# Attention and FFN over 32 images on one core: one order table for all engines, FFN weights made an iteration earlier, and the first score pass's distances added by VectorE with its maximum

**Profiler page.** How to read it: one execution, slowest core, us unless ns; L and a number is a source line. 1 busy time by engine, 2 the same in 40 slices (tenths; PEclk the granted TensorE clock), 3 DMA queues, 4 the chain that set the end, 5 groups by cost and what they waited for, 6 DMA issues and landing times.

```text
span 1972.4 us, 51589 instructions
## 1 busy us (share of the span) xinstructions
PE 1764.0 (89%) x15606; PEld 1386.2 (70%) x15606; DVE 1251.6 (63%) x2688; ACT 1132.8 (57%) x2665; POOL 864.8 (44%) x768
## 2 busy tenths in 40 slices
PE   3679999999999999999999999999999999999985
PEld 2457777777777777777777777777777777777764
DVE  4467666666676666666666666666666666666641
ACT  1256665556665565666566666655566655666551
POOL 5754444344444433444434344443444544334312
PEclk9599999999999999999999999999999999999998
DMA  4122222221222222122222212222212222221210
GB/s 115 54 63 63 77 81 79 77 69 56 71 78 77 83 68 75 49 77 83 75 81 68 70 58 75 81 79 77 69 57 70 78 77 83 69 74 49 71 37 14
DMA packets 169074, 138.44 MB, mean 70 GB/s; under 512 B 29673, under 2 KB 160283, under 8 KB 169019
## 3 DMA queue, kind: packets, MB, share of 16 engines
q1 hardware_dynamic: 169040, 138.00, 21.8%
HBM read 22.73 MB, written 10.91 MB: 17 GB/s over the span
## 4 chain that ended last, share of the span: by engine, by line
PE 48%; DVE 17%; issue 14%; ACT 10%; POOL 10%; DVEq 1%; ACTq 0%; POOLq 0%; DMA 0%; SPq 0%
PE bank L1107 26%; PE slot L1058 10%; PE bank L1079 6%; DVE row_max L819 5%; ACT probsT L656 4%; PE slot L1060 3%; POOL act_T_low L491 3%; DVE stats L824 2%; DVE x2T_low L813 2%; PE bank L1099 2%; ACT x L692 2%; POOL var_eps L477 2%; POOL rstd L480 2%; ACT o_normT_high L624 1%; ACT relu_T L687 1%
## 5 line engine op out<-in xcount | busy, mean ns | idle before, releaser
L819 DVE TENSOR_REDUCE row_max<-slot 128x2 f32<-128x666 f32 (+1 forms) x768 | 630.5, 844 | 247.5 <-PE slot L1060 247.4
L656 ACT ACTIVATE probsT<-slot 128x333 f32<-128x333 f32 (+1 forms) x1536 | 580.0, 444 | 304.1 <-PE slot L1060 301.2
L1060 PEld LDWEIGHTS slot<-diagonal,ident_bf 128*128 128x128 bf16 (+1 forms) x3072 | 324.0, 105 | 124.5
L1060 PE MATMUL slot<-diagonal,ident_bf 128*128 128x128 bf16 (+1 forms) x3072 | 406.5, 213 | 0.0
L1058 PE MATMUL slot<-k_aug,q_aug 105*128 105x333 bf16 (+1 forms) x1536 | 353.6, 312 | 49.7 <-ACT probsT L656 37.6
L1058 PE MATMUL slot<-q_aug,k_aug 108*128 108x333 bf16 (+1 forms) x1536 | 350.8, 310 | 4.0 <-DVE row_max L819 4.0
L491 POOL TENSOR_TENSOR act_T_low<-relu_T,act_T_high 128x666 fp32r<-128x666 f32 x128 | 206.1, 1611 | 281.4 <-DVE act_T_high L949 188.3
L1079 PE MATMUL bank<-probsT,v_sb 128*32 128x333 f32 (+1 forms) x3072 | 242.2, 447 | 1.5 <-DVE w1T_low L789 1.1
L1107 PE MATMUL bank<-w2T,act_T_high 128*128 128x256 f32 (+1 forms) x768 | 196.6, 294 | 19.0 <-POOL act_T_low L491 18.4
L517 POOL TENSOR_TENSOR qk<-qk,qk_parts 128x666 f32<-128x666 f32 x64 | 93.5, 1461 | 267.6 <-DVE qk_parts L912 260.7
L565 POOL TENSOR_TENSOR x<-x,h_mid 128x768 f32<-128x768 f32 x32 | 58.1, 1815 | 307.6 <-DVE x L876 307.6
(11 more groups left out here) (127 smaller groups left out, 3324.9 us busy)
## 6 DMA issues: line engine op xcount, KB each, us to landing
q_aug<-qk_parts SPq DMA_DIRECT2D x768, 41.6 KB, 2.2
k_aug<-qk_parts SPq DMA_DIRECT2D x768, 41.6 KB, 2.2
v_sb<-v_next SPq DMA_DIRECT2D x32, 768.0 KB, 4.1
h_old<-h_bias SPq DMA_DIRECT2D x32, 384.0 KB, 2.7
imgA<-x_dram SPq DMA_DIRECT2D x32, 256.0 KB, 3.9
out_dram<-x SPq DMA_DIRECT2D x32, 256.0 KB
imgB<-x_dram SPq DMA_DIRECT2D x32, 128.0 KB, 3.6
imgB<-x_dram SPq DMA_DIRECT2D x32, 112.0 KB, 2.8
```

Source lines behind the costliest of these rows:

```text
L656: last = act.activation(probsT[0:rows(t), h % RING, t, :], slot[k][0:rows(t), i, 0:S], ACT.Exp, scale=slope(h))
L819: dve.tensor_reduce(row_max[0:rows(t), (p // 2) % 2, t, 2 * (p % 2):2 * (p % 2) + 2], slot[k][0:rows(t), :, 0:S], AX.X, ALU.max).then_inc( ...
L1060: last = pe.matmul(slot[k][0:rows(t), i, here], ident_bf[0:rows(t), 0:rows(t)], diagonal[0:rows(t), int(what == "exp"), 0:rows(t)], start= ...
```

**Timings so far.**

| | before |
|---|---|
| time, median of 3 | 1974.67 us (1974.3 to 1974.96) |
| the profiled execution | 1974.18 us, span 1972.4 us |
| TensorE matmul busy | 1764.0 us (89%), 15606 instructions |
| VectorE busy | 1251.6 us (63%), 2688 instructions |
| ScalarE busy | 1132.8 us (57%), 2665 instructions |
| GpSimd busy | 864.8 us (44%), 768 instructions |

**Task.**

```python
# per image: x (256 x 256), txt (77 x 256); 32 images
out = conv2x2(x, KERNEL=[[1, 0], [0, -1]], [[0, -1], [1, 0]])       # padding at the right and below
h = clip(sum(abs(out)), 0, 1)                                      # 256 rows of 256
h = concatenate([h, txt], axis=1)                                  # S = 333 rows, D = 256

def attn(x):                                                       # 16 heads of 16
    q, k, v = split(x @ W_qkv.T + b_qkv)
    scores = einsum('bhqd,bhkd->bhqk', q, k) / sqrt(16)
    bias = -slopes[:, None, None] * abs(pos[None, :] - pos[:, None])
    probs = softmax(scores + bias[None], axis=-1)
    return (probs @ v) @ W_out.T + b_out

def bitlinear(x, w_latent):
    scale = clip(mean(abs(w_latent), axis=1), 1e-5, None)
    w = clip(round(w_latent / scale), -1, 1)                       # ternary weights
    return x @ (w * scale).T

def ffn(x):                                                        # hidden 1024, rank 16
    h = bitlinear(x, w_fc) + gate * (x @ v.T @ fast_b.T @ u.T)
    r = maximum(h, 0)
    return bitlinear(r * r, w_proj)

h = h + attn(layernorm(h))
h = h + ffn(layernorm(h))
```

**Modification.**

- One table ORDER gives each step's order for all engines: the score units (0, 1, 2) stand among the general products, and names with a star are work without a bank of its own on VectorE or ScalarE. The assignment of products to the two banks is written out.
- A max unit has two matmuls over 96 rows instead of two over 105 to 108 rows and two distance matmuls. VectorE adds the distances from a table `dist` in SBUF and takes the maximum in one operation for each head, which writes the sum back over the scores in PSUM.
- The FFN's weights are made in iteration -1, and VectorE rounds them, not GpSimd. `relu_T` holds all eight chunks instead of four. Two small operations of each layer norm and some setup memsets go from GpSimd to VectorE.

```diff
+BW = S + 2 * P
...
-GENERAL = {
-    0: [("xt0", "next"), ("pv3", "prev"), ("y2", "late")],
-    1: [("xt1", "next"), ("otok3", "prev")],
...
-}
-WEIGHTS = {0: ["low_bv"], 1: ["low01"], 2: ["low23"], 3: ["low45"], 4: ["low67"],
-           6: ["w1t0"], 7: ["w1t1"], 8: ["w1t2"], 9: ["w1t3"], 11: ["scale2"],
-           14: ["w2t0", "w2t1"], 15: ["w2t2", "w2t3"]}
-SQUARE_STEPS = {10: 0, 11: 2, 12: 4, 13: 6}
...
+ORDER = {
+    0: [0, "pv3", "xt0", 1, "xt1", 2, "mt1", "low_bv"],
+    1: [0, 1, "otok3", "y2", 2],
+    2: [0, 1, "ont1", "qk0", 2],
+    3: [0, 1, "proj0", "*scales1", "*tern0", "*split", 2],
+    4: [0, 1, "*wo", "qk1", "proj1", "*high0", "mt2", "low01", 2, "*norm2"],
+    5: [0, "*middle0", "pv0", 1, 2],
+    6: [0, "qk2", "*normalize2", "qk3", "*tern2", "otok0", 1, "*tern1", 2],
+    7: [0, "v01", 1, "x2t0", 2, "*split", "*high1", "low23", "x2t1"],
+    8: [0, "low45", "*edges", 1, 2, "*tern3", "pv1", "ffn0", "mt3"],
+    9: [0, 1, 2, "*middle1", "ffn1"],
+    10: [0, 1, "ffn2", "low67", "otok1", "w1t0", 2, "*square0", "w1t1", "ffn3"],
...
+    15: [0, 1, 2, "*split", "y1", "w2t2", "otok2", "w2t3", "*normalize1"],
 }
...
-            ("load", it < B - 2), ("weights", it == 0))
+            ("load", it < B - 2), ("weights", it == -1))
...
-        relu_T = sb("relu_T", [P, 4, S])
+        relu_T = sb("relu_T", [P, NM, S])
...
             def make_rstd(k, n):
 
-                wait_alone(pool, moments_done[k], n + 1)
-                pool.tensor_scalar(var_eps[:, k, :], moments[:, k, :, 1], EPS, None, ALU.add)
-                pool.tensor_scalar(neg_mean[:, k, :], moments[:, k, :, 0], -1.0, None, ALU.mult).then_inc(eps_added[k], 1)
                 wait_alone(pool, eps_added[k], n + 1)
...
-            def ternary(dst, below, w, half, i):
-
-                pool.tensor_scalar(below, w[:, i, :], half[:, 1, i:i + 1], None, ALU.is_lt)
-                pool.tensor_scalar(dst, w[:, i, :], half[:, 0, i:i + 1], None, ALU.is_gt).then_inc(ternary_step, 1)
...
-                return pool.tensor_tensor(dst, dst, below, ALU.subtract).then_inc(ternary_step, 1)
...
+                dve.tensor_scalar(diagonal[:, :], steps_f[:, 2 * P:3 * P], 0.0, 2.0, ALU.min, ALU.mult)
+                step(dve.tensor_scalar(dist[:, :], steps_f, -1.0, None, ALU.mult))
+                step(dve.tensor_tensor(dist[:, :], steps_f, dist[:, :], ALU.min))
...
+            def ternary(w, half, out, i, below):
+
+                step(dve.tensor_scalar(below, w[:, i, :], half[:, 1, i:i + 1], None, ALU.is_lt))
+                step(dve.scalar_tensor_tensor(out=w[:, i, :], in0=w[:, i, :], scalar=half[:, 0, i:i + 1], in1=below,
+                                              op0=ALU.is_gt, op1=ALU.subtract))
...
                 wait_alone(dve, scored[k], slot_uses_max(n, p, second) + 1)
-                dve.tensor_reduce(row_max[0:rows(t), (p // 2) % 2, t, 2 * (p % 2):2 * (p % 2) + 2],
-                                  slot[k][0:rows(t), :, 0:S], AX.X, ALU.max).then_inc(emptied[k], 1)
+                for i in range(2):
+                    at = 2 * (p % 2) + i
+                    last = dve.tensor_tensor_reduce(slot[k][0:rows(t), i, 0:S], slot[k][0:rows(t), i, 0:S],
+                                                    dist[0:rows(t), (2 - t) * P:(2 - t) * P + S], 1.0, -3.0e38, ALU.add,
+                                                    ALU.max, row_max[0:rows(t), (p // 2) % 2, t, at:at + 1])
+                last.then_inc(emptied[k], 1)
...
+                wait_alone(dve, moments_done[k], n + 1)
+                dve.tensor_scalar(var_eps[:, k, :], moments[:, k, :, 1], EPS, None, ALU.add)
+                dve.tensor_scalar(neg_mean[:, k, :], moments[:, k, :, 0], -1.0, None, ALU.mult).then_inc(eps_added[k], 1)
...
                     if what == "max":
-                        lhs, rhs = q_aug[0:KLIN, h, here], k_aug[0:KLIN, h, :]
+                        lhs, rhs = q_aug[0:KPROD, h, here], k_aug[0:KPROD, h, :]
                     else:
                         lhs, rhs = k_aug[0:KMAX, h, here], q_aug[0:KMAX, h, :]
-                    pe.matmul(slot[k][0:rows(t), i, 0:S], lhs, rhs, start=True, stop=False)
-                for i in range(2):
+                    last = pe.matmul(slot[k][0:rows(t), i, 0:S], lhs, rhs, start=True, stop=(what == "max"))
+                for i in range(2 if what == "exp" else 0):
                     last = pe.matmul(slot[k][0:rows(t), i, here], ident_bf[0:rows(t), 0:rows(t)],
-                                     diagonal[0:rows(t), int(what == "exp"), 0:rows(t)], start=False, stop=True)
+                                     diagonal[0:rows(t), 0:rows(t)], start=False, stop=True)
                 last.then_inc(scored[k], 1)
...
             def body(it):
                 for s in range(STEPS):
-                    for unit in UNITS[s % 2]:
-                        scores(it, s // 2, s % 2, *unit)
-                    for name, part in GENERAL[s]:
-                        if has(part, it):
+                    for name in ORDER[s]:
+                        if name in (0, 1, 2):
+                            scores(it, s // 2, s % 2, *UNITS[s % 2][name])
+                        elif name in BANK_OF and has(part_of(name), it):
                             general(name, it)
```

More of the change, by code:

```diff
@@ L66 @@
-WEIGHTS = {0: ["low_bv"], 1: ["low01"], 2: ["low23"], 3: ["low45"], 4: ["low67"],
-           6: ["w1t0"], 7: ["w1t1"], 8: ["w1t2"], 9: ["w1t3"], 11: ["scale2"],
-           14: ["w2t0", "w2t1"], 15: ["w2t2", "w2t3"]}
-SQUARE_STEPS = {10: 0, 11: 2, 12: 4, 13: 6}
-USES = [use for s in range(STEPS) for use in GENERAL[s] + [(name, "weights") for name in WEIGHTS.get(s, ())]]
+ORDER = {
[17 rows of a table added]
+}
+PART_OF = dict(xt="next", mt="own", qk="next", v="next", pv="own", otok="own", ont="own", proj="prev", x2t="prev",
+               ffn="prev", y="prev")
@@ new lines @@
+ROUNDED = {"*round2": 2, "*round6": 6}
+PREPARE = ["*scales1", "*tern0", "*tern1", "*tern2", "*tern3", "*wo", "*scales2", "*proj0", "*proj1"]
+SQUARES = {"*square0": 0, "*square2": 2, "*square4": 4, "*square6": 6}
+PART_OF.update(pv3="prev", otok3="prev", ont1="prev", mt0="next", y2="late")
+BANK_OF = {name: k for k, names in enumerate((
+    "xt0 otok3 mt1 ont1 qk1 proj0 mt2 qk3 x2t0 ffn1 pv1 mt3 otok1 v2 ffn5 ffn7 pv2 otok2 y0 low_bv low01 low45 low67 w1t2 scale2 w1t3 w2t2".split(),
+    "pv3 y2 xt1 qk0 proj1 qk2 pv0 otok0 v01 x2t1 ffn0 ffn2 ffn3 ffn4 ffn6 ont0 mt0 y1 low23 w1t0 w1t1 w2t0 w2t1 w2t3".split(),
+)) for name in names}
@@ L72, with part_of, kind_of @@
+PART_OF.update(low_bv="weights", low="weights", w1t="weights", scale="weights", w2t="weights")
+def part_of(name):
+    return PART_OF[name] if name in PART_OF else PART_OF[name.rstrip("0123456789")]
+def kind_of(name):
+    return (name[:-1], int(name[-1])) if name[-1].isdigit() else (name, 0)
+USES = [use for s in range(STEPS) for use in [(name, part_of(name)) for name in ORDER[s] if name in BANK_OF]]
 BANKS = 2
-EVERY = [name for name, part in USES if part != "weights"]
-ONCE = [name for name, part in USES if part == "weights"]
@@ L565, in body @@
                     pool.tensor_tensor(y_sb[:, :, :], y_sb[:, :, :], h_mid[:, :, :], ALU.add).then_inc(y_summed, 1)
-                if has("weights", it):
-                    ternary_fc((4, 5, 6, 7))
+                if has("load", it):
+                    differences(it + 2)
                 if has("next", it):
@@ L588, in body @@
                     low_part(nxt, 1)
-                if has("weights", it):
-                    ternary_proj()
                 if has("prev", it):
[L592 to L596, removed]
+                    low_squares(it, 0)
+                    low_squares(it, 2)
+                    low_squares(it, 4)
+                    low_squares(it, 6)
                 if has("load", it):
@@ L665, in take_general @@
                     take_maxima(name, it, n)
+                if kind == "w1t":
+                    take_wait(act, name, it)
+                    act.activation(w1T[0][:, n // 2, 4 * P * (n % 2):4 * P * (n % 2 + 1)], bank[BANK_OF[name]][:, :],
+                                   ACT.Copy).then_inc(w1T_high, 1)
+                if kind == "w2t":
+                    take(name, it, w2T[:, 2 * n:2 * n + 2, :].rearrange("p m d -> p (m d)"))
                 if kind == "xt":
@@ L674, in take_general @@
                 if kind == "ffn" and n % 2 == 0:
-                    if not (isinstance(it, int) and it == 1 and n < 4):
-                        wait_alone(act, squares_ready, (it - 1) * 4 + n // 2 - 1)
-                    take(name, it, relu_T[:, n % 4, :], func=ACT.Relu)
+                    if not (isinstance(it, int) and it == 1):
+                        wait_alone(act, squares_ready, (it - 1) * 4)
+                    take(name, it, relu_T[:, n, :], func=ACT.Relu)
             def square(it, m):
@@ L799, in prepare_proj, with take_low_rank @@
                     last.then_inc(scale2_ready, 1)
```

(107 more changed lines are left out.)

208 lines of the change are left out of this document (56 added, 152 removed), and 5 rows, old and new, of the table ORDER.

**After the run.** Run time went down by 8.7%.

| | before | after |
|---|---|---|
| time, median | 1974.82 us (4 runs) | 1802.2 us (1800.95 to 1807.19, 4 runs) |
| ratio | 1 | 0.9129, 95% interval 0.911 to 0.9148 |
| the profiled execution | 1974.18 us, span 1972.4 us | 1807.19 us, span 1805.4 us |

A forecast was written before the change was run, and what follows sets the result against it. The prediction took the loop to be bound by TensorE. From 1975 us it took 92 us for the distance matmuls, gave back 15 us for waits and took 15 us for the start: 1883 us, range 1845 to 1945.

The forecast's parts named there:

- 92 us of matmuls leave the queue that sets the end, and all of it shows as long as VectorE keeps up.: TensorE in the loop: 768 first-pass units each lose a distance matmul pair of 0.12 us, 92 us less time.
- 15 us are given back for waits in the new order.: Loop: 15 us of the gain lost to slots that come free later and to waits in the new order.
- The new operations cost 1.15 us for a unit, 7 us per image.: VectorE, first-pass maxima: two operations of 333 elements cost 1.15 us a unit instead of 0.845, 7 us more per image.
- The sum of 48 us for an image: VectorE in the loop: about 48 us of work for an image of about 56 us, still under TensorE.
- The rival by which the operation takes near 1.0 us for 333 elements: VectorE gets 28 us more per image and bounds the loop at about 67 us: about 2190 us; slower had 0.11.
- 15 us for the start.: Start, 40 to 80 us: FFN weight rounding leaves GpSimd for VectorE, weights made while few scores exist; 15 us gained.

**Why the prediction had the direction right and the size wrong.**

The forecast was 1883 us, from 1845 to 1945 us; the kernel took 1802.2 us. Its way was right; its main step, and the sign of what it gave the order, were wrong.

In what follows a score unit is two score matmuls of TensorE and what empties their PSUM slot: VectorE's row maxima (a max unit) or ScalarE's exponentials (an exp unit). The distances are the pair of short matmuls in a max unit that VectorE takes over. The period is the time from one image to the next.

**What the main cause is.** The new order of the work, with two small layer-norm operations that changed engine along with it, and not the distances, made most of the gain. With everything changed but the distances, which stayed on TensorE, the kernel took 1845.89 us, 6.6% less than before. The period of the loop fell from 58.00 to 54.43 us although TensorE's work per image stayed at 53.7 to 53.9 us: its idle time went from 4.13 to 0.75 us. The distances then brought the period from 54.43 to 53.05 us and the time from 1846 to 1802 us.

**"92 us of matmuls leave the queue that sets the end, and all of it shows as long as VectorE keeps up."** This step failed. With only the distances moved in the kernel before, the kernel took 2171.38 us, as VectorE stood still for 5.1 us at the top of every turn of its loop. With 30 tiny operations ahead of that loop the stall was gone and the kernel took 1977.75 us, a ratio of 0.9995 (0.9983 to 1.0006): nothing of the 92 us shows. TensorE was busy for 52.04 instead of 53.87 us per image and idle for 5.96 instead of 4.13 us. TensorE's share of busy time of 93% looked like a bound, but the loop of the old order was tied together by TensorE's waits for the other engines, which have their own work behind them. The chain of waits of the kernel before said so; here it is, as shares of the span by engine, and behind it that of the kernel with the order changed and the distances still on TensorE:

```profile
PE 48%; DVE 17%; issue 14%; ACT 10%; POOL 10%; DVEq 1%; ACTq 0%; POOLq 0%; DMA 0%; SPq 0%
```

```profile
PE 86%; issue 4%; DVE 3%; SPq 2%; ACT 2%; DMA 1%; POOL 1%; ACTq 0%; POOLq 0%; DVEq 0%
```

Only in the second does work taken from TensorE become time, and also there not in full. The busy time fell by 53.68 - 51.56 = 2.12 us per image, and 0.74 us came back as idle time, mostly waits for the loads of Q and K: 1.38 us of the period, times 31 is 43 us, against the measured 44 us. The size of the term was too large as well: units of 77 partitions gave back 0.07 us and not 0.12 us, so that 16 x 0.12 + 8 x 0.07 = 2.5 us per image was the most there was, 79 us and not 92. (The 0.12 us was read behind an exp unit; behind a max unit it is the same, 1002.46 to 1002.58 us.)

**"15 us are given back for waits in the new order."** The sign was wrong. The prediction took the order as a cost to the gain of the distances. In the list of waits of the kernel before, five waits of TensorE recur in every iteration and sum to about 3.8 us of 58. These were the price of the old order, and they could be read ahead. The three largest, from 300 to 1500 us, were ScalarE's exponentials, which empty a slot, 26.1 us in 21 times; the low half of the transposed FFN input, 18.0 us in 21 times; and VectorE's normalised head outputs, 15.9 us in 41.

What in the order did it was taken apart with the distances on VectorE. From the old order (a period of 58.00 us, the run at 1977.75 us) to the new one with the three units still in front of each step (55.30 us, 1871.8 us) it is 2.70 us per image; from there to the new kernel, with products between the units, 2.25 us and 70 us of time. With the units in front TensorE waited 35.0 us in 66 times for slots that VectorE had not emptied. The 2.70 us hold products in other steps and other banks and two small operations of each layer norm that went from GpSimd to VectorE, and no run has these apart. The layer norm is a rival there, for the chain of waits of the kernel before has the first of its two operations once in an iteration (start, us):

```profile
905.41 1.05 POOL var_eps L477
```

Room for eight chunks instead of four between the FFN's products and their squares is no part of it: with four chunks the kernel took 1800.94 us.

**"The new operations cost 1.15 us for a unit, 7 us per image."** The operation was sized about right by itself, 528 ns for a head where about 504 was read from the neighbours. For handing out the maximum 70 ns was put in with no row behind it; it measured 138 ns. But this read-out overlaps the next operation, and two heads take 0.94 us where one reduce took 0.80 to 0.85. VectorE's work grew by 42.6 - 38.4 = 4.2 us per image in the old order, 43.0 - 38.7 = 4.3 us in the new one, not 7. The sum of 48 us for an image was too high for a second reason: its 40.73 us were VectorE's work in 60 us, and an image took 58.00 us and had 38.4 us of it. The rival by which the operation takes near 1.0 us for 333 elements did not come true.

**"15 us for the start."** The number is near, its reason is shown in part. Everything but the distances gained 129 us, and 31 x (58.00 - 54.43) = 111 us of it are shorter periods, which leaves 18 us. With the weights made in iteration 0 and all else changed, the kernel took 1823.61 us, 21 us more than the new kernel, at the same period, and its first output sum came at 198.9 us, where it came at 196.2 us before and at 180.8 us after. So the place of the weights carries the gain of the start. What it is worth that VectorE rounds them and not GpSimd was not run alone.

In sum, of 173 us: the distances 44 us, where 92 - 15 were counted; the start some 18 us, where 15 were counted; and some 111 us from the order of the loop, where nothing was counted.

**What to carry to other kernels.**

A busy share of 93% does not say that less work on that engine is less time. Sum the waits of that engine that recur in every iteration, and see what share of the chain is its own; where several engines share the chain, change the order first and take work away afterwards, for the same edit of the distances was worth 0 us in one order and 44 us in the other. The share of the chain is a hint and no measure: the new kernel has 60% of its chain on TensorE, which is busy for 97% of a period. Put independent products between units that take turns in a few slots, so that the engine that empties them has time. When a loop gets slower for no visible cause, look at the top of its body for "issue" and at the packets of the queues of instructions before the cause is sought in the arithmetic.

**What the runs showed of the hardware that was not expected.**

The place of a loop body in an engine's instruction stream can cost 10% of the time. In the compiled program VectorE's loop body of 289 instructions started near the 450th instruction of its stream, and VectorE stood still for 5.1 us at every turn, 152 instruction packets were fetched instead of 14, and the kernel took 2171.38 us; with the same body 30 instructions later, near the 480th, no such wait of more than 0.3 us was left, 17 packets were fetched, and it took 1977.75 us. The changed kernel's body has 293 instructions and starts, by the same count, near the 480th too, with 16 packets; the kernel before has 217 instructions in it. The longer VectorE loop that the distances bring thus carries a risk that the prediction did not name, and that this kernel missed by luck of its place.

The Trainium skill, "Runtime: NRT & Kernel Launch", section "Instruction fetch mechanics", states that most engines hold two blocks of 256 instructions (TensorE more) and that a taken branch to a target outside them has to wait for a fetch. By that rule a body of 289 instructions can lie in two blocks, which stay, or in three, which are fetched again at every turn; the packets of the two runs agree with it. Where the blocks' borders lie in the stream was not measured, so this reading of the 30 instructions is argued from the page and the packets, and the runs show only that the shift alone removes the stall.

A stop of TensorE of 5.09 us was followed by a stretch with a granted clock of 0.55 on average over 7 us, so partly at the lower of its two levels: 16 matmuls of 256 columns started 0.21 us apart and filled 3.69 us, where such a group took 2.16 us ahead of the stop, in a stretch with a granted clock of 1.00. With the stall of 5.1 us this makes about 6.6 us of the 65.12 - 58.00 = 7.1 us by which the period was longer than without the stall.
